# Attention over pooled keys: the row maxima run four periods ahead of the scores instead of five

**Profile.** One profiled execution on the slowest core, in us unless ns is written; L12 is line 12 of the kernel. 1 busy time (PEld: TensorE's weight loads), 2 busy tenths in 40 slices (PEclk: granted clock), 3 DMA queues, 4 the chain that ended last, 5 costly groups with the idle time before them and its releaser, 6 DMA issues. The chain is left out here.

```text
span 1722.4 us, 53394 instructions; the slowest of 8 cores (577.9 to 1722.4 us)
## 1 busy us (share of the span) xinstructions
PE 1535.8 (89%) x23218; PEld 699.8 (41%) x23218; DVE 1437.1 (83%) x2129; ACT 1182.2 (69%) x2226; POOL 1370.7 (80%) x667
## 2 busy tenths in 40 slices
PE   0189788999999999999999999999999999988558
PEld 0056433344444444444444444444444444432238
DVE  7678788799999989999998999999899999970294
ACT  1288366567777777777777777777777777767542
POOL 3156337789999999999999999999999999889420
PEclk9999989899999999999999999999999999999778
DMA  9757358688899999899889998989999898998496
GB/s 289 247 159 215 89 111 171 137 165 181 179 187 190 186 184 187 183 196 186 179 182 185 199 185 182 185 180 196 187 187 183 179 184 178 195 185 177 106 237 142
DMA packets 108347, 312.47 MB, mean 181 GB/s; under 512 B 50666, under 2 KB 58186, under 8 KB 106986
## 3 DMA queue, kind: packets, MB, share of 16 engines
q0 software_dynamic: 40896, 223.36, 65.4%
q1 hardware_dynamic: 66986, 84.74, 17.3%
q10 hardware_dynamic: 224, 0.88, 0.1%
HBM read 57.80 MB, written 25.88 MB: 49 GB/s over the span
## 5 line engine op out<-in xcount | busy, mean ns | idle before, releaser
L1380 DVE TENSOR_REDUCE part_max<-max_ps 128x1 f32<-128x512 f32 x1575 | 1145.3, 787 | 115.8 <-PE max_ps L1156 112.1
L1249 ACT ACTIVATE probs<-score_ps 128x512 f32<-128x512 f32 x1944 | 1001.5, 606 | 284.5 <-PE score_ps L1171 281.2
L1316 POOL TENSOR_TENSOR prob_sum<-prob_sum,probs 128x1536 f32<-128x1536 f32 x247 | 973.1, 3940 | 8.2 <-DMA probs<-probs 2.6
L1171 PE MATMUL score_ps<-q_ring,k_ring 98*32 98x512 f16 x7776 | 666.7, 383 | 20.3 <-DMA q_ring<-maxima 8.9
L1156 PE MATMUL max_ps<-k_ring,q_ring 96*32 96x512 f16 (+1 forms) x8400 | 635.7, 361 | 26.1 <-DVE max_split L1395 15.0
L1183 PE MATMUL out_ps<-probs,v_ring 128*32 128x384 f32 x5184 | 477.3, 487 | 0.0
L1297 POOL DMA_DIRECT2D probs<-probs x284 | 328.0, 1166 | 100.0 <-PE out_ps L1183 88.4
L1171 PEld LDWEIGHTS score_ps<-q_ring,k_ring 98*32 98x32 f16 x7776 | 207.6, 96 | 369.9 <-ACT probs L1249 218.2
L1156 PEld LDWEIGHTS max_ps<-k_ring,q_ring 96*32 96x32 f16 x8400 | 216.6, 96 | 270.9 <-DVE part_max L1380 90.5
L1183 PEld LDWEIGHTS out_ps<-probs,v_ring 128*32 128x32 f32 x5184 | 154.5, 110 | 153.9 <-issue 134.3
L1316 POOL TENSOR_TENSOR prob_sum<-probs 128x1536 f32<-128x1536 f32 x36 | 130.7, 3631 | 19.3 <-issue 19.2
(11 more groups left out here) (155 smaller groups left out, 866.6 us busy)
## 6 DMA issues: line engine op xcount, KB each, us to landing
probs<-probs POOLq DMA_DIRECT2D x284, 768.0 KB, 7.4
x_ring<-x SPq DMA_DIRECT2D x18, 768.0 KB, 7.3
pieces<-x SPq DMA_DIRECT2D x8, 1536.0 KB, 24.0
q_ring<-q_parts SPq DMA_DIRECT2D x96, 96.0 KB, 6.2
q_parts<-q_st SPq DMA_DIRECT2D x24, 288.0 KB, 3.2
attention_out<-o_norm SPq DMA_DIRECT2D x36, 192.0 KB
att_late<-attention_out SPq DMA_DIRECT2D x4, 1152.0 KB, 19.5
xb<-x_mine SPq DMA_DIRECT2D x6, 576.0 KB, 21.2
```

The lines of the kernel that those rows point to most:

```text
L1171: last = nc.tensor.matmul(score_ps[strip * D:(strip + 1) * D, n % SCORE_BANKS, :], k_ring[0:3 * D + 2, t // CHUNKS % 2, col:col + D], q_ri ...
L1249: nc.scalar.activation(probs[:, kb % RING, at:at + BANK], score_ps[:, n % SCORE_BANKS, :], ACT.Exp, scale=SCALE).then_inc(drained, 1)
L1316: nc.gpsimd.tensor_tensor(whole, first, slot(t, 2 * pair), ALU.add).then_inc(adds_done, 1)
L1380: nc.vector.tensor_reduce(out, src, AX.X, ALU.max).then_inc(last_read if ends_tile(g) else max_read, 1)
```

**Starting point.**

| what | value |
|---|---|
| median of 3 timed runs (lowest, highest) | 1790.14 us (1730.67, 1800.95) |
| profiled execution: its own time, span | 1724.44 us, 1722.4 us |
| span of cores 0, 2, 4, 6 | 1721.5, 1719.9, 1722.4, 1715.9 us |
| span of cores 1, 3, 5, 7 | 577.9 to 579.2 us |
| busy share of the span: PE, DVE, POOL, ACT | 89%, 83%, 80%, 69% |
| L1380, VectorE's reads of maxima | 1575, mean 787 ns |
| L1316, GpSimd's adds | 247, mean 3940 ns, and 36, mean 3631 ns |

**Task.**

```python
x = x + L0(_gn(x))        # x: (2, 384, 96, 96)
x = x + L1(_gn(x))        # displaced copies, each with a 5x5 depthwise filter
# L0: concatenation of windowed attention (_hifi) and of this, per image:
def _lofi(x, Wl_q, Wl_kv, Wl_proj, bl_proj):      # 6 heads of 32
    q = x @ Wl_q                                  # 9216 queries a head
    k, v = mean_of_2x2(x) @ Wl_kv                 # 2304 keys a head
    attn = softmax(q @ k.T * SCALE)
    return (attn @ v) @ Wl_proj + bl_proj
```

**Modification.** One entry leaves the list of pairs that make two periods of maxima. The loop then has three such pairs, at 3, 12 and 21, and behind pair 30 the maxima are four periods ahead of the pair they are made in, where they were five. A tile's last unit is made in pair 4 of the tile before, where it was in pair 3. The number of units, reads, scores and folds is the same.

```diff
     MAX_FIRST = PERIOD
-    EXTRA_AT = (3, 12, 21, 30)
+    EXTRA_AT = (3, 12, 21)
     assert MAXU == PERIOD * PAIRS
```

**Estimate beforehand.** TensorE and VectorE hand work to each other, with rounding and fold both exposed. 20 us from tiles plus 2 us net from the doubled pair gave 22 us of 1724 us, ratio 0.987: 1767 us from the 1790 us median, range 1702 to 1785 us.

**Effect.** New time over old: 0.9855, so faster.

The kernel took 1700.61 us (median of 6, 1697.18 to 1772.92), the kernel before 1748.15 us (median of 6, 1723.21 to 1800.95); the ratio is 0.9855, 95% interval 0.982 to 0.9889. The medians mix two levels, since in some executions of either kernel the cores of one die run at a lower granted clock and the time is 1765 us or more (two of the three runs behind the first median of 1790 us were such); the ratio leaves these out. The profiled execution has a span of 1698.5 us, where it had 1722.4 us: 23.9 us less.

The account below looks back on a forecast made before the run.

Parts of the forecast that it names:

- pairs 3 and 4 of a tile: Steady tile: rounding moves behind pair 4's reads, under weighing and fold; 9.74 us becomes 9.09 us, 0.65 us a tile.
- the one tile of the kernel before: Between its third and fourth doubled pair: 5.19 us with the rounding inside, VectorE still waiting 0.49 us for TensorE.
- 20 us over some 31 tiles: Tiles with the lead of five periods: 0.65 us less in each of some 31, 20 us.
- four pairs of lead: Maxima still come four pairs, some 16 us, ahead of the scores that need them.
- 2 us net: One doubled pair less saves about five reads, 3.7 us; one more pair near the end carries maxima; 2 us net.
- GpSimd's adding: Adding of probabilities may cap the gain: GpSimd waits 1.2 us a tile for TensorE; 0.65 us fits, little left.
- the worst case: GpSimd's last sum comes after the earlier fold; TensorE stands, losing the gain and 0.3 us a tile: about 1800 us.
- 22 us of the profiled 1724 us: Whole kernel: expected gain of 22 us on the profiled 1724 us, a ratio of 0.987.
- on the median of 1790 us is 1767 us: Last step, whole kernel: ratio 0.987 applied to the median of 1790 us gives 1767 us.
- the rounding unhidden: End of pair 3: nothing hides the rounding, 4.62 us against 3.90 us in an ordinary pair, costing 0.72 us.
- VectorE's idle time: Before the fold of pair 5: VectorE stands idle for 1.52 us, so the fold is paid again behind the rounding.

**Why the prediction was right about the change and wrong in its time.**

The main cause: in the kernel before, with the maxima made five periods ahead, a tile's maxima were rounded in an ordinary pair of key blocks, and TensorE, whose order is fixed, stood before the next unit of maxima that needs the bank of the transposed maxima until the rounding was done with it. With the maxima four periods ahead the rounding runs while TensorE weighs the values and folds the sums over the partitions, and that wait is gone. From the scores before that unit to the unit itself it was 1.07 us, and is 0.43 us in a pair without the rounding. This took 0.65 us from a tile (37.64 to 36.98 us where nothing else interferes) and 17.0 us from the 29 steady tiles. With the maxima four periods ahead but the fold moved a pair later, the tile was 37.64 us again, TensorE's wait for the rounding was 10.3 us in 800 us where the kernel before had 10.2 us, and the kernel took 0.9948 of the time before (0.9919 to 0.9977), against 0.9855 with the fold in its place. So it is the meeting of the two, and not the lead.

- Predicted: pairs 3 and 4 of a tile, behind which the rounding lies before and after the change, go together from 9.74 to 9.09 us. Measured: 9.10 us. This was read from the one tile of the kernel before whose maxima were already four periods ahead, and it held to 0.01 us.
- Predicted: 20 us over some 31 tiles. Measured: 17.0 us over 29, 0.59 us a tile. Five of these tiles lost 0.2 to 0.4 us again, and in each of the five the scores waited 0.8 to 0.9 us for the transfer of the rounded maxima. The prediction took the maxima's four pairs of lead as ample; in fact that wait is 6.4 us in 12 tiles of the 800 us that the waits cover on core 4, where the kernel before has none. On core 2 it is 7.4 us in 14 tiles, and with 0.25 us more work ahead of the rounding it was 11.3 us in 15. The last three tiles, 117.70 us before and 117.36 us after, show no gain to speak of.
- Predicted: 2 us net for one pair fewer that makes two periods of maxima, 3.7 us less something at the end. Measured: the step between the second and third fold fell by 5.10 us, of which 0.65 us is the rounding and some 4.4 us the pair, and the last three tiles didn't lengthen. This term was sized too small. No cost of the additional pair of maxima near the end is to be seen, though single executions differ there by more than it could cost.
- Predicted: GpSimd's adding might cap the gain, and in the worst case turn it into a loss with about 1800 us. Neither came. Its wait for TensorE went from 26.0 to 10.8 us in 800 us, and the fold's wait for its sum, 0.2 us there before, has no row of its own after. ScalarE waited for an add in three of those tiles, 2.6 us in all, and two of the three were 36.98 and 36.99 us all the same. In the last three tiles the fold does wait for GpSimd's sum, 7.3 us in all before and 4.7 us after.
- Predicted: 22 us of the profiled 1724 us, a ratio of 0.987. Measured: 23.9 us of span and 0.9855 (0.982 to 0.9889). The two misses above, some 2 to 3 us too much for the tiles and 2.4 us too little for the pair, nearly cancel; that the sum came out so close is luck in part. Of the 23.9 us 1.8 us lie in stretches that differ between executions anyway.
- Predicted: 1767 us, between 1702 and 1785 us. Measured: 1700.61 us. The step that failed is the last one, "on the median of 1790 us is 1767 us". Three times were known, 1730.67, 1790.14 and 1800.95 us, and a profiled execution of 1724.44 us. The gain was worked out from rows of the latter, and the ratio put on the middle one of the former. Of the six executions of the kernel before that are known now, three took 1723 to 1731 us, so 1790 us is not the level of the execution that the rows come from. 0.987 of 1724.44 us is 1702 us. A range around that would have held the time; the one given began there, so a gain only 2 us above the forecast one fell out of it.

The prediction left open in which way the rounding cost time: it called the rounding unhidden and spoke of VectorE's idle time. The runs settled it. Two spare reductions behind the rounded values in the kernel before, 0.25 us a tile, left the tile at 37.64 us and the ratio at 0.9994; the same two ahead of the rounding made it 37.89 us. With the transposed maxima in a bank that TensorE needs one unit later, the tile fell to 37.42 us and TensorE's wait from 10.2 to 5.3 us. So it was TensorE's wait for the bank, and not VectorE's own time.

**What to carry to other kernels.**

In this kernel a short serial step cost what the fixed-order engine waited for it, not what the engine that ran it spent. Elsewhere, look for a stretch where that engine has long work that doesn't need the result, and shift the step's place in the period until the two meet; a tile at the ends of the schedule, where the lead differs, may already show the price. Then look at what the later result feeds: here one period less left the transfer of the maxima too little time in some tiles. And take the absolute time from the same execution as the rows that the gain was read from.

**What the runs showed of the hardware.**

- A VectorE operation on 128x32 elements took 2.4 to 2.5 us in the median instead of 0.19 us when its inputs moved from PSUM to SBUF, and ended within 0.15 us of GpSimd's running add; it took up to 3.98 us in the longest case. From PSUM it took 0.19 us every time, with such an add running or not. It happened for a tensor_scalar with one SBUF input and for a scalar_tensor_tensor with two. The transpose from SBUF, right before it and under the same add, took 0.21 us.
- The rounding was 2.3 us longer then, but the tile 3.3 us (37.64 to about 40.97 us). In those runs TensorE's granted clock fell after its wait, and its mean from 600 to 1400 us is 0.96, where the kernel before has 1.00. Timeline of TensorE, core 2, with the transposed maxima in SBUF and the maxima five periods ahead:

```profile
954.68 0.62 PE L1157 MATMUL max_ps<-k_ring,q_ring 96*32 96x512 f16 x4 [2.25 <-DVE part_max L1381]
...
955.94 2.40 PE L1184 MATMUL out_ps<-probs,v_ring 128*32 128x384 f32 x16
```

Sixteen matmuls of the weighing take 2.40 us there and 1.46 us elsewhere; the difference of 0.94 us is about what the tile lost beyond the rounding's own 2.3 us. The table of that core by stretch (us, busy time and count of each engine, then clock, DMA share and GB/s):

```profile
950.00:954.00 4.00, 2.44 (x44) 1.04 (x36) 3.79 (x7) 2.56 (x5) 4.00 (x3) 1.00 0.86 175
954.00:958.00 4.00, 3.31 (x28) 1.12 (x32) 3.56 (x6) 0.60 (x1) 0.57 (x1) 0.57 0.94 190
958.00:962.00 4.00, 4.00 (x68) 1.47 (x60) 1.77 (x3) 2.29 (x5) 3.31 (x2) 1.00 0.74 144
```

The clock is 0.57 of full speed in the stretch after the wait of 2.25 us, most of it at the lower level (1.2 GHz), and back at 1.00 in the next one. The wait of 0.47 us in the kernel before had no such effect: its clock is 1.00 in the steady part.
